# Attention weights in a macaron block: value strips first and centred on GpSimd, query and key strips one by one, and bf16 copies kept for the second batch

### Which function is being tuned?

```python
x = x + 0.5 * ffn(layernorm(x))        # router, q/k/v of 4 heads, softmax over 2048 keys, output product
x = x + attn(layernorm(x))
x = x + 0.5 * ffn(layernorm(x))

def attn(x):
    q = (x @ Wq.T).reshape(B, T, 16, 64)
    k = (x @ Wk.T).reshape(B, T, 16, 64)
    v = (x @ Wv.T).reshape(B, T, 8, 128)
    q, k = rotary(rmsnorm(q)), rotary(rmsnorm(k))
    ...
    out = (attn[:, :, 0] - lam * attn[:, :, 1]) @ v
    out = layernorm(out) * (1 - LAMBDA_INIT)          # over the 128 columns of a head
    return out @ Wproj.T
```

### What does the change do?

In batch 0 the eight strips of Wv are loaded first, four f32 buffers at a time, in the part of `big_b` that later holds the key weights. VectorE only sums each head's columns; GpSimd scales the sums and adds them, writing the centred bf16 strip. The 16 strips of Wq and Wk follow one by one, each when ScalarE has finished 6 more groups, from group 26 on (`FFN_GROUPS` is 128). During the projection of batch 0 three DMAs write the bf16 weights, 2 MB each, to DRAM. In batch 1 all strips are read from these copies: no cast, no sum and no centring.

```diff
@@ -89,6 +89,7 @@
 
         self.qhat_d = nc.dram_tensor("qhat_d", [S, D], BF16, kind="Internal").ap()
         self.khat_d = nc.dram_tensor("khat_d", [S, D], BF16, kind="Internal").ap()
+        self.wqkv_d = [nc.dram_tensor(f"w{n}_d", [D, D], BF16, kind="Internal").ap() for n in "qkv"]
         self.vhat_d = nc.dram_tensor("vhat_d", [S, NH * 129], BF16, kind="Internal").ap()
 
         sbuf = lambda n, s, d: nc.alloc_sbuf_tensor(n, list(s), d).ap()
@@ -181,8 +182,8 @@
         self.mean_tmp = [self.wo.bitcast(F32)[:, i * 256:(i + 1) * 256] for i in range(2)]
         self.z_tiles = [self.zstrip[:, i * 1024:(i + 1) * 1024] for i in range(4)]
 
-        self.wv_strip = zf[:, 1024:2048]
-        self.wv_mean = self.zst[:, 260:268]
+        self.wv_strips = [self.big_b.bitcast(F32)[:, (4 + i) * D:(5 + i) * D] for i in range(4)]
+        self.wv_means = [self.zst[:, 8 * i:8 * i + 8] for i in range(NC)]
         self.z_turned = [self.qk_strm[:, 6144 + i * 1024:7168 + i * 1024] for i in range(2)]
         self.p_core = [scr12[:, i * 1024:(i + 1) * 1024] for i in range(4)] + [
             self.qk_strm[:, 4096 + i * 1024:5120 + i * 1024] for i in range(2)]
@@ -204,8 +205,8 @@
         self.d_sel = [a(f"d_sel_{n}") for n in ("q01", "kv01", "qkv23")]
         self.d_zf = [a(f"d_zf{i}") for i in range(3)]
         self.d_wo = a("d_wo")
-        self.d_aw = [a(f"d_aw{i}") for i in range(2)]
-        self.d_wv = a("d_wv")
+        self.d_aw = [a(f"d_aw{n}") for n in "qkv"]
+        self.d_wv, self.d_kept = [a(f"d_wv{i}") for i in range(4)], a("d_kept")
         self.d_qk = [a(f"d_qk{i}") for i in range(4)]
         self.d_v = [a(f"d_v{i}") for i in range(2)]
         self.d_qT = [a(f"d_qT{i}") for i in range(6)]
@@ -234,7 +235,7 @@
 
         self.ap, self.ap_copy, self.ap_sq, self.ap_ms, self.ap_rs = a("ap"), a("ap_copy"), a("ap_sq"), a("ap_ms"), a("ap_rs")
         self.ap_norm, self.ap_cos, self.ap_sin, self.ap_rope = a("ap_norm"), a("ap_cos"), a("ap_sin"), a("ap_rope")
-        self.wv = a("wv")
+        self.wv, self.wv_sum = a("wv"), a("wv_sum")
         self.av, self.av_ones, self.av_ev = a("av"), a("av_ones"), a("av_ev")
 
         self.cs, self.ce, self.cm, self.ca, self.cf = a("cs"), a("ce"), a("cm"), a("ca"), a("cf")
@@ -610,11 +611,19 @@
         pe_ffn_out(t, k, f, NT - 1)
 
 
+def values_weighted(t, k, b):
+
+    if b == 0:
+        t.wait_ge(k.wv, NC)
+    else:
+        t.wait_ge(k.d_aw[2], 16 * NC)
+
+
 def pe_attn_qkv(t, k, b):
     f, L = 2 * b, 3 * b + 1
     for i in range(2):
         t.wait_ge(k.d_aw[i], 128 * (b + 1))
-    t.wait_ge(k.wv, 8 * (b + 1))
+    values_weighted(t, k, b)
 
     def project(tt, wb, bank):
         for fc in range(NC):
@@ -1126,24 +1135,22 @@
         dve_ln_apply(v, k, c, 3 * b + 3, j)
         dve_mean(v, k, c, 2 * b + 2, j)
 
-    def centre_values(ch):
-
-
-        strip = k.wv_strip.rearrange("p (h d) -> p h d", h=NH)
-        v.reduce_sum(k.wv_mean, strip, axis=AX.X)._wait_ge(k.d_wv, 16 * (8 * b + ch + 1)).then_inc(*c.on(k.dve))
-        v.tensor_scalar(k.wv_mean, k.wv_mean, -1.0 / 128, None, ALU.mult)._wait_ge(*c.at).then_inc(*c.on(k.dve))
-        v.tensor_tensor(k.wselg[:, ch * D:(ch + 1) * D].rearrange("p (h d) -> p h d", h=NH), strip,
-                        k.wv_mean[:, :, None].broadcast_to([128, NH, 128]), ALU.add)._wait_ge(*c.at).then_inc(*c.on(k.wv))
-
-    centre_at = {(3 * ch + 2) // 2 + 1: ch for ch in range(NC)} if ci == 0 else {}
+    def sum_values(ch):
+
+        v.reduce_sum(k.wv_means[ch], k.wv_strips[ch % 4].rearrange("p (h d) -> p h d", h=NH), axis=AX.X)._wait_ge(
+            k.d_wv[ch % 4], 16 * (ch // 4 + 1)).then_inc(*c.on(k.wv_sum))
+
+    sum_at = [(0, 1, 2), (3, 4, 5), (6, 7)] if f == 0 else []
+    for ch in sum_at[0] if sum_at else ():
+        sum_values(ch)
     for i in range(NT):
         fixup(i)
         if i >= 1:
             add_output(i - 1)
         if ci == 0 and i >= 1:
             norm_after(i - 1)
-        if i in centre_at:
-            centre_values(centre_at[i])
+        for ch in sum_at[i + 1] if i + 1 < len(sum_at) else ():
+            sum_values(ch)
         if ci and b + 1 < NB:
             if i >= 2:
                 norm_next_batch(i - 2)
@@ -1352,9 +1359,9 @@
     g.dma_start(out=k.sinb_bf.rearrange("p (t j) -> p t j", j=32),
                 in_=k.cst["rope_sin"].rearrange("(t p) j -> p t j", p=128)).then_inc(k.d_rope, 16)
     for b in range(NB):
-        pool_ffn(g, k, b, 0)
+        pool_ffn(g, k, c, b, 0)
         pool_attn(g, k, c, b)
-        pool_ffn(g, k, b, 1)
+        pool_ffn(g, k, c, b, 1)
         if b + 1 < NB:
             pool_early(g, k, b)
         pool_exchange(g, k, b)
@@ -1388,13 +1395,33 @@
         g.dma_start(out=k.x_tile(tt), in_=xv[b, tt]).then_inc(k.d_x[tt], 16)
 
 
+STRIPS_FROM, STRIP_GROUPS = 26, 6
+
+
 def load_square(g, dst, src, sem):
 
     return g.dma_start(out=dst.rearrange("p (c f) -> p c f", f=D),
                        in_=src.rearrange("(c p) f -> p c f", p=128)).then_inc(sem, 16)
 
 
-def pool_ffn(g, k, b, ci):
+def pool_centre_values(g, k, c, ch):
+
+    mean = k.wv_means[ch]
+    g.tensor_scalar(mean, mean, -1.0 / 128, None, ALU.mult)._wait_ge(k.wv_sum, ch + 1).then_inc(*c.on(k.pool))
+    g.tensor_tensor(k.wselg[:, ch * D:(ch + 1) * D].rearrange("p (h d) -> p h d", h=NH),
+                    k.wv_strips[ch % 4].rearrange("p (h d) -> p h d", h=NH),
+                    mean[:, :, None].broadcast_to([128, NH, 128]), ALU.add)._wait_ge(*c.at).then_inc(*c.on(k.wv))
+
+
+def pool_keep_weights(g, k):
+
+    for i, held in enumerate((k.big_b[:, 0:NC * D], k.big_b[:, NC * D:2 * NC * D], k.wselg)):
+        g.wait_ge(k.ap, 2 * (3 + 3 * i))
+        g.dma_start(out=k.wqkv_d[i].rearrange("(c p) f -> p c f", p=128),
+                    in_=held.rearrange("p (c f) -> p c f", f=D)).then_inc(k.d_kept, 16)
+
+
+def pool_ffn(g, k, c, b, ci):
     f = 2 * b + ci
     w = k.wts
     slot = [k.big_b[:, i * NC * D:(i + 1) * NC * D] for i in range(2)]
@@ -1421,19 +1448,27 @@
         pool_late(g, k, b)
     if ci == 0:
 
-        strips = [(c, name) for c in range(NC) for name in ("attn_wqT", "attn_wkT", "attn_wvT")]
         g.wait_ge(k.fv, 16 * (f + 1))
-        for i, (ch, name) in enumerate(strips):
-            if i % 2 == 0 and i:
-                g.wait_ge(k.d_zf[(i // 2 - 1) % 3], 16 * z_uses(f, i // 2 - 1))
-            src = w[name][ch * 128:(ch + 1) * 128, :]
-            if i % 3 < 2:
-                g.dma_start(out=slot[i % 3][:, ch * D:(ch + 1) * D], in_=src).then_inc(k.d_aw[i % 3], 16)
-            else:
-
-                if ch:
-                    g.wait_ge(k.wv, 8 * b + ch)
-                g.dma_start(out=k.wv_strip, in_=src).then_inc(k.d_wv, 16)
+        chunk = lambda a, ch: a[ch * 128:(ch + 1) * 128, :]
+        if b:
+            for ch in range(NC):
+                g.dma_start(out=k.wselg[:, ch * D:(ch + 1) * D], in_=chunk(k.wqkv_d[2], ch)).then_inc(k.d_aw[2], 16)
+        else:
+            for ch in range(NC):
+                if ch >= 4:
+                    pool_centre_values(g, k, c, ch - 4)
+                    g.wait_ge(k.wv, ch - 3)
+                g.dma_start(out=k.wv_strips[ch % 4], in_=chunk(w["attn_wvT"], ch)).then_inc(k.d_wv[ch % 4], 16)
+            for ch in range(NC - 4, NC):
+                pool_centre_values(g, k, c, ch)
+            g.wait_ge(k.wv, NC)
+        for j in range(2 * NC):
+            i, ch = j // NC, j % NC
+            g.wait_ge(k.fe, FFN_GROUPS * f + STRIPS_FROM + STRIP_GROUPS * j)
+            src = k.wqkv_d[i] if b else w[("attn_wqT", "attn_wkT")[i]]
+            g.dma_start(out=slot[i][:, ch * D:(ch + 1) * D], in_=chunk(src, ch)).then_inc(k.d_aw[i], 16)
+        if b == 0:
+            pool_keep_weights(g, k)
 
 
 def pool_mean(g, k, c, b, j):
@@ -1464,6 +1499,7 @@
             k.d_vl[i], 16)
 
     g.wait_ge(k.ap, 32 * b + 31)
+    g.wait_ge(k.d_kept, 48)
     load_values(0, 0, 3)
     load_values(1, 3, 7)
     g.wait_ge(k.ap, 32 * b + 32)
```

### Where does the old version spend its time?

One profiled execution on the slowest core, in us unless ns is written; L12 is line 12 of the kernel. 1 busy time (PEld: TensorE's weight loads), 2 busy tenths in 40 slices (PEclk: granted clock), 3 DMA queues, 4 the chain that ended last, 5 costly groups with the idle time before them and its releaser, 6 DMA issues.

```text
span 1806.5 us, 51960 instructions; the slowest of 8 cores (1795.0 to 1806.5 us)
## 1 busy us (share of the span) xinstructions
PE 1560.6 (86%) x21068; PEld 1045.3 (58%) x21068; DVE 1174.4 (65%) x2613; ACT 1228.3 (68%) x1532; POOL 453.5 (25%) x600
## 2 busy tenths in 40 slices
PE   5787789998899998787849777999889999969786
PEld 1265544445777887365525555444477888846554
DVE  6456678875667777466656467788756777767122
ACT  1159865557889996159931998555598899821996
POOL 2101100003347777101120010000132677750000
PEclk9899999998999999899969999999999999989998
DMA  9614833238122221415863365323541222150122
GB/s 227 111 32 93 119 65 88 79 92 190 32 43 43 49 43 35 74 49 156 169 135 80 69 124 93 77 83 87 153 91 37 43 50 43 32 83 12 44 81 90
DMA packets 261468, 148.95 MB, mean 82 GB/s; under 512 B 229924, under 2 KB 230964, under 8 KB 261240
## 3 DMA queue, kind: packets, MB, share of 16 engines
q1 hardware_dynamic: 230502, 71.61, 20.8%
q0 software_dynamic: 29632, 73.74, 17.0%
q10 hardware_dynamic: 1106, 0.28, 0.1%
HBM read 78.67 MB, written 33.62 MB: 62 GB/s over the span
## 4 chain that ended last, share of the span: by engine, by line
PE 57%; ACT 26%; DMA 7%; DVE 4%; issue 4%; POOL 2%; POOLq 0%; DVEq 0%
PE ps L622 18%; PE ps L714 12%; ACT reg_a L838 10%; ACT scr L838 7%; PE ps L691 7%; PE ps L670 5%; PE ps L516 3%; PE ps L513 3%; ACT pt L838 3%; PE ps L529 3%; ACT scr L916 3%; DMA big_b<-qk_strm 2%; DMA y<-x_res 2%; ACT qk_strm L916 1%; DMA wselg<-ffn_wq,sel_rows 1%
## 5 line engine op out<-in xcount | busy, mean ns | idle before, releaser
L916 ACT ACTIVATE scr<-ps 128x1024 bf16<-128x1024 f32 x364 | 354.6, 1034 | 47.8 <-PE ps L691 47.2
L568 PE MATMUL ps<-qk_strm 64*128 64x128 bf16 x4096 | 195.7, 220 | 86.8 <-ACT reg_a L838 37.8
L838 ACT ACTIVATE reg_a<-ps 128x1024 bf16<-128x1024 f32 x256 | 237.3, 1130 | 4.1 <-PE ps L568 4.0
L714 PE MATMUL ps<-big_b,scr 128*128 128x129 bf16 x2912 | 225.2, 222 | 12.2 <-DVE zstrip L1239 8.2
L622 PE MATMUL ps<-big_b,reg_a 128*128 128x512 bf16 x1024 | 228.2, 381 | 3.2 <-DVE zstrip L1098 3.2
L568 PEld LDWEIGHTS ps<-qk_strm 64*128 64x128 bf16 x4096 | 124.0, 95 | 151.4 <-issue 140.8
L714 PEld LDWEIGHTS ps<-big_b,scr 128*128 128x128 bf16 x2912 | 176.3, 98 | 37.7 <-issue 19.0
L916 ACT ACTIVATE qk_strm<-ps 128x1024 bf16<-128x1024 f32 x180 | 180.1, 1037 | 17.1 <-PE ps L691 16.7
L622 PEld LDWEIGHTS ps<-big_b,reg_a 128*128 128x128 bf16 x1024 | 100.4, 98 | 125.7 <-issue 6.3
L838 ACT ACTIVATE scr<-ps 128x1024 bf16<-128x1024 f32 x172 | 168.2, 1112 | 5.3 <-PE ps L568 5.3
L1480 POOL TENSOR_TENSOR scr<-scr,tri_bf 128x256 bf16<-128x256 bf16 x172 | 116.7, 682 | 164.7 <-ACT scr L916 164.5
(11 more groups left out here) (171 smaller groups left out, 2754.9 us busy)
## 6 DMA issues: line engine op xcount, KB each, us to landing
x_res<-x POOLq DMA_DIRECT2D x32, 512.0 KB, 10.8
y<-x_res POOLq DMA_DIRECT2D x32, 512.0 KB, 3.9
vhat_d<-vprod SPq DMA_DIRECT2D x32, 258.0 KB, 3.0
zstrip<-attn_wvT POOLq DMA_DIRECT2D x16, 512.0 KB, 3.9
qhat_d<-zstrip SPq DMA_DIRECT2D x32, 256.0 KB, 2.0
big_b<-vhat_d POOLq DMA_DIRECT2D x4, 1032.0 KB, 7.7
big_b<-attn_wqT POOLq DMA_DIRECT2D x16, 256.0 KB, 5.3
big_b<-attn_wkT POOLq DMA_DIRECT2D x16, 256.0 KB, 4.9
```

The source lines that it names most:

```text
L568: i = t.matmul(pw[:, hi * 512 + j * 128:hi * 512 + (j + 1) * 128], k.ksel[hi * 64:(hi + 1) * 64, hp * S + kt * 128:hp * S + (kt + 1) * 128 ...
L714: i = t.matmul(k.pb[m % 2][:, hi * 129:(hi + 1) * 129], k.p_core[n % 6][:, c0:c0 + 128], k.values(kt)[:, p * 129:(p + 1) * 129], start=(kt ...
L838: s.activation(out=k.p_ffn[ci][n % 6], in_=ffn_buffer(k, "scores", n), func=AF.Exp, scale=0.125)._wait_ge(k.fs, FFN_GROUPS * f + n + 1).th ...
L916: s.activation(out=k.p_core[n % 6], in_=core_buffer(k, "scores", n), func=AF.Exp, scale=0.125)._wait_ge(k.cs, CORE_GROUPS * b + n + 1).the ...
```

### How fast was the old version?

| what | before |
|---|---|
| time, median of 3 runs | 1808.83 us (1806.79 to 1977.3) |
| profiled execution, its own time | 1808.33 us |
| its span, slowest core (core 1) | 1806.5 us (cores 1795.0 to 1806.5) |
| TensorE (matmul) busy | 1560.6 us, 86% |
| ScalarE busy | 1228.3 us, 68% |
| VectorE busy | 1174.4 us, 65% |
| GpSimd busy | 453.5 us, 25% |
| HBM read, written | 78.67 MB, 33.62 MB |

### What was predicted before the run?

ScalarE was taken to bound the two stretches where weights load beside attention. 1808.8 - 4 (turns of z) - 0.5 (VectorE) + 0.5 (writing copies) = 1804.8 us, between 1797 and 1812.

### Did it help?

New time over old: 0.9938, so faster.

| | before | after |
|---|---|---|
| time, median of 7 runs | 1808.83 us | 1797.71 us (1793.74 to 1892.83) |
| ratio to before | | 0.9938, 95% interval 0.9927 to 0.9949 |
| profiled execution, its own time | 1808.33 us | 1797.71 us |
| VectorE busy | 1174.4 us | 1146.0 us |
| HBM read, written | 78.67, 33.62 MB | 72.38, 39.91 MB |

The kernel is 0.6% faster, 11.1 us by the medians.

A forecast was written before the change was run, and what follows sets the result against it.

The forecast's parts named there:

- In the second batch ScalarE therefore hardly idles: First feed-forward block, second batch: exponentials take about 120.9 us, ScalarE is busy 120.91 us, so it hardly idles before their end.
- The 5 us come from two turns of z.: First batch: ScalarE's 5 us idle come from z's DMA turns (10.18, 6.88 us) behind weight strips; 4 us won.
- VectorE's relief is worth 0.5 us.: Beside attention VectorE loses centring, 8 times 1.2 us a batch, and the second batch's sum; worth 0.5 us in all.
- The copies' writing costs nothing: Writing 6 MB during the projection should cost nothing, as TensorE runs 162.32 us in one piece; 0.5 us left for it.
- The way to a longer time, 1815 us,: Last key strip lands late and kept copies disturb the projection's stores: both batches wait some 3 us, time 1815 us.

### Why was the prediction right on direction and short on size?

The forecast was 1804.8 us, a gain of 4.0; the time is 1797.71 us, a gain of 11.1. The direction and the stages were right. That the time lies within the range, by 0.7 us, is luck: two terms were wrong, and one thing behind them.

**The main cause.** Value strips of 512 KB in f32 used to pass beside the middle of attention, most of them leaving within 1.1 us with a query strip and every second one with a key strip as well, and TensorE's own instruction fetches came late beside them. TensorE then stood still until 1.0 to 1.9 us after a fetch had landed, went on, after the longest of these gaps, at half clock, and ScalarE ran out of scores. With bursts of a value, a query and a key strip put back into the middle of the changed kernel (the turns, which are transposing DMAs, made plain DMAs of the same bytes in both), the exponentials of batch 1 stretched from 119.1 to 124.4 us and TensorE's gaps that end behind a fetch grew from 0.7 to 5.4 us; the kernel before, with the same plain DMAs, has 124.8 and 4.7 us. In batch 0 they went from 120.1 to 123.0 and from 2.1 to 3.7 us, where the kernel before has 124.0 and 3.8. The change moved the value strips to the start in batch 0, replaced them by bf16 copies, also at the start, in batch 1, and lets the other strips leave one at a time. The prediction named this move as the gain, but saw its worth in the turns of z and not in TensorE's fetches.

**"In the second batch ScalarE therefore hardly idles", and so has next to nothing to win there.** This step failed: between its first and its last exponential ScalarE idled 6.1 us there in the kernel before (mean of the cores), and nothing after. The prediction took the end of the last ScalarE row on the chain, 1117.94 us, for the end of the exponentials. The chain leaves ScalarE there; the last exponential starts at 1120.5 us. It also set against that end a busy time, 120.91 us, that holds ScalarE's later work up to 1131 us. Busy time of core 1 for 997.2 to 1122 us, and ScalarE's waits in it (us in total, times, longest), would have shown it:

```profile
997.20:1122.00 124.80, 97.30 (x2096) 69.78 (x2089) 75.63 (x134) 119.40 (x140) 12.22 (x23) 0.99 0.55 101
```

```profile
ACT pt L838 <- PE ps L568: 3.0, 2, 1.6
ACT scr L838 <- PE ps L568: 2.7, 3, 1.2
```

That is 5.7 us, against 0.7 us on core 3 after the change; 0.7 us of either is the wait for the first exponential. The same reading made 5 us out of 9.4 in batch 0 (7.4 and 2.6 us in the same view of core 1, 116.3 to 246 us, of which 0.6 stand before the first).

**"The 5 us come from two turns of z."** Half right, and only for batch 0. By the traces 1.3 us of ScalarE's 6.6 us idle there follow a wait for a turn, and 0.8 of 6.1 in batch 1; 3.1 and 3.7 us follow a TensorE gap without a wait. With the turns as plain DMAs the first stretch of the kernel before is 2.3 us shorter and the second 0.8. Core 1 had two slow turns on its chain and was read as the rule. With bursts of three strips put into the changed kernel, moving them from between the turns onto the turns changed the stretches by 1 us at most.

**"VectorE's relief is worth 0.5 us."** About right by itself: the old VectorE work put back into the changed kernel cost 0.8 us in batch 0, less than the cores differ by, and nothing in batch 1. It has an indirect part: with one value buffer, the release of that buffer by VectorE let the next value strip go and the strips queued behind it, so it helped to form the bursts. The old kernel (turns as plain DMAs) without the centring itself, its buffer released at the same places, gained 0.8 and 1.9 us; why in batch 1 more than the put-back work cost there is open.

**"The copies' writing costs nothing", 0.5 us set aside.** No cost of it is shown, and none is excluded. The projection stayed at 162.32 us. From the projection's first product to the last exponential of attention the changed kernel took 0.2 us more in batch 0 and 0.9 us more in batch 1, where nothing is written; without the writing batch 0 took 1.7 us less there, on cores that differ by 4 us. Reading copies instead of f32 in batch 1 is worth 1.2 us: so much longer its exponentials took with the copies left out.

**The way to a longer time, 1815 us,** was a last key strip that lands late and keeps the projection waiting. It landed 9.1 to 11.7 us before the projection began, on all cores and in both batches.

Open: whether the bytes of the value strips count or that three strips leave at once. Bursts of a query and a key strip at the turns cost 0.4 us in batch 0; with a bf16 value strip as third, 2.0 us in batch 1; with an f32 one, 1.9 us in batch 0 and 6.0 us in batch 1 (both numbers of batch 1 hold the 1.2 us of query and key strips read as f32). That the fetch waits on a DMA engine behind the strips is read from the order of packets; no run took the fetches away. And with the turns as plain DMAs the change gains only 5.9 us of its 11.1 us in the slowest core, 7.5 of 12.5 us in the mean of the cores; where the rest comes from was not followed beyond the 2.5 us by which the stretches differ.

### What carries over to other kernels?

A gap of TensorE that the profile gives to "issue", in the middle of a row of products, is a reason to look at the instruction queue's packets and at which large transfers stood before them; so is an unusually long gap that it gives to another engine, if it ends just behind such a packet. Move bulk loads that nothing needs yet to where TensorE has slack, and look for a single buffer that makes several transfers leave at once. Read an engine's idle time from its own waits, on several cores; the chain shows where it leaves an engine, not when that engine's work is done.

### What did the runs show of the hardware that was not expected?

- TensorE's instruction fetches are DMA packets of 16.4 KB. Beside weight strips they came so late that TensorE stood 2.99 us (and 3.71 us at most, on core 6 of the kernel before), in products that wait for nothing. Of 359 gaps over 0.8 us in the stages with strips, those put down to a DMA left out, 358 ended 1.0 to 1.9 us after such a packet had landed. The Trainium skill, "DMA: Bandwidth & Descriptors", section "Queues, rings and completion order", says that a DMA engine takes turns between queues packet by packet; no run here shows the order inside one engine.
- After the standstill of 2.99 us the granted clock was 0.50. The exponentials of the kernel before held 11.5 and 9.4 us at that clock, those after 6.8 and 3.4 us. Of ScalarE's 6.6 us idle in batch 0 of the kernel before, 4.7 us lay in such a stretch or began within 2 us behind one.
- GpSimd's centring addition took 1.90 us where VectorE's took 1.23 us, and in the changed kernel it delays nothing that the trace shows.
